# Moving two of the z product pairs and one weight load inside a software-pipelined Mamba-style layer kernel

## The diff under test

The second pair of z products moves from step 5 to step 3, so on PE it comes ahead of out product 0 and not behind it. The third pair moves from step 13 to step 18, behind out product 15 (step 17) and ahead of the dt products 8 to 11 (step 18). On SP the spreading of B and C, and the two loads of pooled sums behind it, move from ahead of the third weight chunk to behind it; the two loads of the running state stay ahead of that chunk and so now come before the spreading. Because the order of the products changes, so do the chunks in the ring (z pair 1, z pair 2 and out 0 are now the first three) and the banks that the products use.

```diff
@@ -140,7 +140,7 @@
 DT_STEP = [[XP_STEP + 1, 8, 18][m // MT] for m in range(KI)]
 SIZES_LAG = 2
-Z_STEP = [n for n in (0, 5, 13, GN_STEP + 1, LN_STEP, IN_STEP[-1] + 1) for _ in range(2)]
+Z_STEP = [n for n in (0, 3, 18, GN_STEP + 1, LN_STEP, IN_STEP[-1] + 1) for _ in range(2)]
 assert DT_STEP[0] < STEPS - 2
@@ -772,12 +772,12 @@
                 for n, (kind, i, _) in enumerate(plan.chunks):
                     if n == VEC_CHUNK and plan is MIDDLE:
                         load_vec(t, s, h)
-                    if n == 2 and t.here is not None:
-                        spread(t.s, t.h)
                     if n == 2 and t.back is not None:
                         load_s(h, 0)
                         load_s(h, 1)
-                    if n == 2 and t.here is not None and t.front is not None:
+                    if n == WR and t.here is not None:
+                        spread(t.s, t.h)
+                    if n == WR and t.here is not None and t.front is not None:
                         load_pr(t, s, h, 0)
                         load_pr(t, s, h, 1)
                     if n >= WR:
```

## The program it belongs to

```python
xp = x.reshape(B, C, 3, H // 3, 3, W // 3).mean(axis=(3, 5))
tok = xp.reshape(B, C, 9).transpose(0, 2, 1) @ pe_w + pe_b          # 2048 -> 768
h = layernorm(tok) * ln_g + ln_b
xs, z = split(h @ in_w)                                             # 768 -> 2 x 1536
xc = silu(depthwise_conv3(xs) + conv_b)
d_r, Bp, Cp = split(xc @ xproj_w)                                   # 48, 16, 16
delta = softplus(d_r @ dtproj_w + dtproj_b)
# scan over the 9 tokens, 16 states a channel
s = exp(delta * A) * s + delta * Bp * xc;  y = sum(s * Cp)
y = (y + xc * D_param) * silu(z)
out = resize(y @ out_w, (B, C, H, W), 'bilinear')                   # 1536 -> 2048
x = x + out
```

## Where the time went without the edit

| | us |
|---|---|
| median of 3 runs | 4439.25 |
| lowest and highest | 4436.82, 4441.06 |
| the profiled execution, its own time | 4446.52 |
| span of its profile | 4444.8 |
| PE busy | 3111.0 (70%) |
| DVE busy | 3348.8 (75%) |
| ACT busy | 1574.4 (35%) |
| POOL busy | 1915.9 (43%) |

### Its profile

How to read it: one execution, slowest core, us unless ns; L and a number is a source line. 1 busy time by engine, 2 the same in 40 slices (tenths; PEclk the granted TensorE clock), 3 DMA queues, 4 the chain that set the end, 5 groups by cost and what they waited for, 6 DMA issues and landing times. The chain is left out here.

```text
span 4444.8 us, 41912 instructions
## 1 busy us (share of the span) xinstructions
PE 3111.0 (70%) x12866; PEld 2258.6 (51%) x12866; DVE 3348.8 (75%) x3164; ACT 1574.4 (35%) x2921; POOL 1915.9 (43%) x1134
## 2 busy tenths in 40 slices
PE   7767765664868869879869779769759167555564
PEld 5545554443646647657647557547637144223232
DVE  6999999249886886886886886886887924565564
ACT  5545543045444345444344444444434400000000
POOL 0000000028686676677677677677667830000000
PEclk9888887776989989989889889879879577555555
DMA  7455452443568568468469469458547337999999
GB/s 305 181 237 214 184 242 121 129 140 89 137 189 225 134 179 229 130 192 231 125 180 242 128 180 245 128 170 239 132 141 207 85 103 286 423 423 423 423 423 397
DMA packets 246093, 954.51 MB, mean 215 GB/s; under 512 B 15552, under 2 KB 85696, under 8 KB 237712
## 3 DMA queue, kind: packets, MB, share of 16 engines
q1 hardware_dynamic: 175264, 649.95, 40.0%
q0 software_dynamic: 36848, 151.38, 17.0%
q10 hardware_dynamic: 33792, 151.00, 8.2%
HBM read 635.83 MB, written 184.32 MB: 185 GB/s over the span
## 5 line engine op out<-in xcount | busy, mean ns | idle before, releaser
L1295 DVE TENSOR_TENSOR_SCAN st<-dA,work_ps 128x1152 f32<-128x1152 f32 x384 | 980.8, 2554 | 234.9 <-ACT dA L1095 110.2
L899 PE MATMUL mm_ps<-us,wring 128*128 128x288 f32 x3072 | 784.9, 413 | 331.8 <-DVE us L296 322.2
L818 POOL TENSOR_TENSOR st<-st,bc 128x1152 f32<-128x1152 f32 x288 | 784.2, 2723 | 360.5 <-DVE st L1295 360.5
L1095 ACT ACTIVATE dA<-xr,neg_a 128x256 f32<-128x256 f32 x1536 | 652.6, 500 | 665.6 <-DVE st L1295 617.5
L899 PEld LDWEIGHTS mm_ps<-us,wring 128*128 128x128 f32 x3072 | 592.6, 194 | 506.1 <-DVE us L296 226.7
L899 PE MATMUL mm_ps<-hid,wring 128*128 128x288 f32 x2304 | 631.0, 437 | 140.0 <-DVE us L1247 63.4
L401 PE MATMUL sums<-xb,st_con 128*128 128x288 f32 x2048 | 531.9, 425 | 207.8 <-DMA xb<-x_dram 207.8
L899 PEld LDWEIGHTS mm_ps<-hid,wring 128*128 128x128 f32 x2304 | 474.2, 207 | 294.5 <-issue 124.4
L401 PEld LDWEIGHTS sums<-xb,st_con 128*128 128x128 f32 x2048 | 407.9, 200 | 331.4 <-issue 214.1
L1486 DVE TENSOR_TENSOR xa<-xa,acc 128x1152 f32<-128x1152 f32 x256 | 336.6, 1351 | 273.0 <-DMA xa<-x_dram 258.8
L1440 PE MATMUL acc<-ap_spread,turned 9*128 9x288 f32 x2048 | 323.5, 737 | 299.7 <-DVE xa L1486 275.8
(11 more groups left out here) (164 smaller groups left out, 3971.7 us busy)
## 6 DMA issues: line engine op xcount, KB each, us to landing
xb<-x_dram SPq DMA_DIRECT2D x64, 2304.0 KB, 14.2
xa<-x_dram SPq DMA_DIRECT2D x64, 2304.0 KB, 49.3
out_dram<-xa ACTq DMA_DIRECT2D x64, 2304.0 KB, 31.1
wring<-outw_dram SPq DMA_DIRECT2D x128, 768.0 KB, 5.9
wring<-inp_dram SPq DMA_DIRECT2D x96, 768.0 KB, 5.0
xr<-st POOLq DMA_DIRECT2D x96, 576.0 KB, 5.7
wring<-pe_dram SPq DMA_DIRECT2D x64, 768.0 KB, 5.2
odd<-st POOLq DMA_DIRECT2D x80, 576.0 KB, 5.1
```

Of the source, the lines that this page charges most:

```text
L818: pool.tensor_tensor(to, v, bc[:, STATE + q * NS:STATE + (q + 1) * NS, :], ALU.mult).then_inc(weighted, 1)
L899: ins = pe.matmul(mm_ps[:, k, 0:TOK], lhs(n), rhs(n), start=(n == 0), stop=(not plus and n == ksteps - 1))
L1095: ins = act.activation(v, d, func, bias=bias, scale=neg_a[:, h, a:a + 1])
L1295: dve.tensor_tensor_scan(st[:, n % NST, :], dA[:, n % NDA, :], drive_ps, 0.0, ALU.mult, ALU.add).then_inc(scanned, 1)
```

## Measured

Run time stayed within half a per cent, up by 0.29%.

| | before | changed |
|---|---|---|
| median of 7 runs, us | 4439.25 | 4452.64 |
| lowest and highest, us | 4436.79, 4443.16 | 4449.04, 4457.17 |
| the profiled execution, its own time, us | 4446.52 | 4452.76 |
| span of its profile, us | 4444.8 | 4451.1 |

The ratio is 1.0029, with a 95% interval from 1.0018 to 1.0041: the change made the kernel slower by 13.4 us. The execution profiled before was itself 7.3 us above its median, so the two traces differ by 6.3 us only; they show where time moved, and the sizes of the effects are taken from the timed runs.

A forecast was written before the change was run, and what follows sets the result against it. The prediction took PE's unbroken stretch from y to the dt products as the bound, with DVE then arriving last. About 21 us over six slots plus 2 us in the seventh gave 4439 - 23 = 4416 us, range 4382 to 4442.

The forecast's parts named there:

- out product 0 would land in the bank of the first z product: Start of the out products on PE: DVE frees that bank only in step 2, about 4.3 us after the start before.
- spreading B and C later would be covered: Spreading on SP: it starts later, behind two state loads and a weight chunk, but its slack was expected to cover that.
- the dt products would stay behind the third pair: PE behind out product 15: the dt products gain only 1.7 us, less a short wait for the z banks.
- strongest way to a loss: Bank waits at out product 0 and dt, or later B and C, cost 3 us net a slot: 4460 us; slower 0.12.
- the sum over the out stretch: PE from out product 0 on: out product 15 ends about 7.7 us earlier, the dt products gain only 1.7 us.
- PE runs without a pause from out product 0 to the dt products: Once y of the half before is complete: a stretch of about 128 us holding two z pairs of 5.98 us each.
- a short wait for the banks of z: At the third z pair, ahead of the dt products: a small deduction from their 1.7 us gain, given no size.
- the group norm's gain: Group norm's sums follow the out products and gain most; DVE then arrives last, gaining 1.5 to 6 us, likeliest 3.5.

## Review

### Why the prediction was wrong

**The main cause.** The forecast was 4416 us, a gain; the kernel took 4452.64 us, 0.29% more than before. The third z pair in step 18 is the cause: with it alone put back into step 13 the ratio to the kernel before was 0.9997 (interval 0.9988 to 1.0006), while with the second pair alone put back it stayed at 1.0023 and with the spreading alone put back at 1.003. In step 18 the pair's 5.98 us stand on PE between the last out product and the four dt products, and two engines read it there in their own order. DVE, which used to wait for this pair in step 15, waits for it in step 20: step 15 went from 13.48 to 4.97 us, and step 20 from 9.00 to 18.32 us (means of the six slots that have both out products and a next half; y is the gated y that the out products wait for). ACT reads the pair in step 19, ahead of the dt products and of the softplus that gives DVE the next step sizes, so those sizes came 1.9 us later than before (135.5 us behind y against 133.6). With five sixths of that pair's matmuls left out and all else kept, the ratio fell from 1.0029 to 0.9979, and the sizes came 4.4 us earlier than in the changed kernel. That shows the time in this place to be on the chain. How the loss divides between DVE's wait and ACT's order is not shown: both hang on the same two products.

**What was right.** The forecast saw that out product 0 would land in the bank of the first z product and start about 4.3 us behind y: it started 4.4 us behind. (The row that it read, DVE's pass over the first two z products, ends 4.6 us after the start of out product 0; 4.3 us fits the first of the two.) It saw that spreading B and C later would be covered: the time was the same with it put back. It saw that the dt products would stay behind the third pair. Its strongest way to a loss, about 4460 us, came near the measured time, but not by its mechanism: putting the second pair back, which removed the bank wait at out product 0, or the spreading, left the loss, and PE had no idle time before these dt products in any of the six slots.

**The step that failed: the sum over the out stretch.** The forecast held that PE runs without a pause from out product 0 to the dt products. It took the two pairs' 12 us out of that stretch one for one, gave 4.3 back for the bank, and so had the last out product end 7.7 us earlier and the dt products about 1.7 us earlier, less a short wait. Measured, the last out product ended 4.1 us earlier and the dt products ended 1.7 us later (means of six slots). From the start of out product 0 to the end of the last, the stretch shrank by 8.4 us, not 12. The stretch had a pause already before: PE waited for out weights about 90 us behind y, 1.6 us in the mean of the six slots, and in the changed kernel 2.9 us. In one slot that was followed closely the stretch shrank by 8.2 us, and the missing 3.8 us can be read: that wait grew from 1.95 to 3.51 us, and the out product behind it took 7.77 us, not 6.09; that is 3.2 us. Out product 2 lost 1.1 us more around a wait for a bank, out product 0 ran 0.9 us quicker, and the two pairs had held PE for 5.82 us each from start to start, not 5.98. The product behind the wait started 91.1 us behind y before and 91.7 us in the changed kernel, so the weights came no earlier, and the pairs taken out had covered part of that wait (in the mean of six slots it was 2.2 us with the second pair alone moved and 1.9 us with the third alone). These are the lines, before and changed:

```profile
2052.45 6.09 PE L899 MATMUL mm_ps<-us,wring 128*128 128x288 f32 x24 [1.95 <-DMA wring<-outw_dram]
```

```profile
2056.96 7.77 PE L899 MATMUL mm_ps<-us,wring 128*128 128x288 f32 x24 [3.51 <-DMA wring<-outw_dram]
```

The slower product is the clock's: the granted clock was 0.83 from 2056 to 2066 us, behind 3.51 us in which PE stood still, and 1.00 in the 10 us after; in the kernel before it stayed at 1.00 over this wait. A mean of 0.83 lies between the two levels, 1.2 and 2.4 GHz, so for part of these 10 us PE was at the lower one. The product behind this wait took over 7.7 us in four of the six slots of the changed kernel, and 6.09 us in all six before.

The forecast also had no term for who reads the third pair in its new place, beyond a short wait for the banks of z. DVE's wait for it in step 20 (8.5 us in that slot) and ACT's read of it ahead of the softplus stand there in its place.

**The second step that failed: the group norm's gain.** The forecast let the group norm's sums follow the out products alone and gain most, and put the gain at 1.5 to 6 us a slot. The wait that stood there before, for the transfer that adds the state behind the out products, did shrink: the last block's channel means were summed from 132.2 us behind y on, before from 137.2. But DVE read the finished sums 0.9 us later (144.1 us behind y against 143.2). The sums of squares need ACT to square a block first, and ACT does this only behind the softplus, which came later: in the slot followed, PE waited 5.2 us for it, although PE had summed the channel means of the same block 6 us earlier. A path that is shown free on PE can still be tied to the delayed one by the order on another engine, here ACT's. The page TensorE: Matmul & The Clock Gate of the Trainium skill, section Architectural detail: the array is 16× 32×32, not 1× 128×128, says that ACT and DVE take their queues strictly in order; the trace agrees, with that squaring at 2104.46 us behind a softplus that it did not need, while its input had been there by 2099.48 us.

**Why the second pair gave nothing.** It was moved into PE's idle time of about 17 us ahead of y, and 5.98 us fit there. But four banks are shared by all products in turn: four z products ahead of out product 0 put that product behind a bank that DVE frees only in step 2. With the third pair in step 13 and DVE finishing the first pair in step 1 the ratio was 0.9972; with the bank wait it was 0.9997. So the wait costs about 11 us in all there; in the changed kernel the same earlier finish took the ratio from 1.0029 to 0.9990, about 17 us. The expectation had been 18 to 30 us; with the third pair in step 13, out product 2 then waits 2.2 us for the next bank, that of the second pair.

**What stays open.** The two traces differ by 6.3 us and the medians by 13.4, so the rows don't add up to the whole loss: from one completion of y to the next a slot took 339.4 us, before 339.0 (mean of six). The price of the third pair's place came out as 14 us with the bank wait and 8 us with the first pair finished earlier, a difference within the intervals of these runs.

### What to carry to other kernels

Moving work on an in-order engine changes what stands behind it as well as what it leaves; ask which products come next there, and which engine waits for them in which step. A place that looks idle on one engine may be paid for by a buffer: when a product moves ahead in a ring of banks, look up which step frees the bank that the next product then gets. Work taken out of a stretch that also waits for weights can give back less than its own time, as it may have covered part of those waits.

### What the runs showed of the hardware

A wait of 3.51 us on PE in the middle of a stretch of matmuls was followed by 24 matmuls that took 7.77 us and not 6.09, with a granted clock of 0.83 over these 10 us. In the kernel before, a wait of 1.95 us at the same place left the clock at 1.00. The length of the wait alone does not decide it: with the third pair back in step 13 a wait of 1.93 us was followed by 7.78 us (granted clock 0.83 from 1717.5 to 1727.5 us), and in the changed kernel with the first pair finished earlier one of 2.95 us by 6.08 us (1.00 from 2720 to 2730 us):

```profile
1718.26 7.78 PE L899 MATMUL mm_ps<-us,wring 128*128 128x288 f32 x24 [1.93 <-DMA wring<-outw_dram]
```

```profile
2721.34 6.08 PE L899 MATMUL mm_ps<-us,wring 128*128 128x288 f32 x24 [2.95 <-DMA wring<-outw_dram]
```

That a wait of a few microseconds can be followed by a lower clock had not been in the forecast.
